# Announcing TensorE's loop-closing branch at the top of each attention iteration

### What is the reference?

```python
qgr, _ = jnp.linalg.qr(q)
kgr, _ = jnp.linalg.qr(k)
attn_grass = jnp.einsum('bhnd,bhmd->bhnm', qgr, kgr) ** 2 * grassman_scale
dots = jnp.einsum('bhnd,bhmd->bhnm', q, k)
attn_eucl = dots * scale
attn_riem = dots ** 2 * riem_scale
a = jnp.concatenate([attn_eucl, attn_riem, attn_grass], axis=1)
inv = (bn_gamma * jax.lax.rsqrt(bn_var + BN_EPS))[:, None, None]
a = (a - bn_mean[:, None, None]) * inv + bn_beta[:, None, None]
a = jnp.einsum('oc,bcnm->bonm', conv_w, a) + conv_b[None, :, None, None]
a = jax.nn.softmax(a, axis=-1)
out = jnp.einsum('bhnm,bhmd->bhnd', a, v)
```

### What does the change do?

The loop helper of the attention builds its loop through the general form, for the one engine that it is called for. On TensorE alone it asks for a hint of the back edge: at the top of each iteration the stream carries an announcement of the branch that closes the loop. The bodies are the same.

```diff
         def blocks(eng, body):
 
             body(0, True, False)
-            with eng.Fori(1, NB - 1) as blk:
+            with nc.Fori(1, NB - 1, engines=[eng.engine], hint_back_edge=eng.engine == mybir.EngineType.PE) as blk:
                 body(blk, False, False)
             body(NB - 1, False, True)
```

### What did one profiled run look like?

How to read it: one execution, slowest core, us unless ns; L and a number is a source line. 1 busy time by engine, 2 the same in 40 slices (tenths; PEclk the granted TensorE clock), 3 DMA queues, 4 the chain that set the end, 5 groups by cost and what they waited for, 6 DMA issues and landing times. The chain is left out here.

```text
span 5656.4 us, 172613 instructions
## 1 busy us (share of the span) xinstructions
PE 5150.6 (91%) x69132; PEld 3272.7 (58%) x69132; DVE 3805.0 (67%) x7594; ACT 3535.2 (62%) x5556; POOL 2547.5 (45%) x1653
## 2 busy tenths in 40 slices
PE   8814999999999999899999999999969999999999
PEld 5502565656566566566566565656646666666666
DVE  7784777777677777677777677767765555555554
ACT  2203877777777777777777777777744444444544
POOL 1141666666666666666666666666650000000000
PEclk9957999999999999999999999999989999999999
DMA  4527001000100100100100100010010000000000
GB/s 136 154 57 210 7 7 22 15 7 7 30 7 7 29 7 7 29 7 7 29 7 7 22 15 7 11 26 7 7 69 12 11 15 7 15 7 15 7 15 8
DMA packets 222718, 152.10 MB, mean 27 GB/s; under 512 B 161104, under 2 KB 202889, under 8 KB 216857
## 3 DMA queue, kind: packets, MB, share of 16 engines
q1 hardware_dynamic: 219592, 134.54, 9.3%
q0 software_dynamic: 1728, 6.29, 0.3%
q10 hardware_dynamic: 784, 1.41, 0.1%
HBM read 73.49 MB, written 51.90 MB: 22 GB/s over the span
## 5 line engine op out<-in xcount | busy, mean ns | idle before, releaser
L857 POOL TENSOR_TENSOR p_s_l<-p_dd,p_s_h 128x1024 f16<-128x1024 f32 x512 | 1093.5, 2136 | 962.1 <-DVE p_s_h L1007 962.1
L932 ACT ACTIVATE p_p<-p_ps_a,p_st 128x512 f32<-128x512 f32 x1024 | 705.3, 689 | 814.2 <-DVE p_st L1016 770.9
L859 POOL TENSOR_TENSOR p_s_l<-p_gg,p_s_h 128x1024 f16<-128x1024 f32 x512 | 1101.3, 2151 | 23.8 <-ACT p_gg L920 23.8
L1143 PE MATMUL p_ps_d<-p_keys,p_q_bd 128*32 128x512 f16 x12288 | 789.6, 392 | 31.7 <-DMA p_keys<-parts_d 31.4
L1059 DVE COPY p_pt<-p_ps_t 128x1024 f32<-128x1024 f32 x512 | 622.0, 1215 | 246.0 <-PE p_ps_t L1178 246.0
L1011 DVE TENSOR_REDUCE p_mx<-p_ps_a 128x1 f32<-128x512 f32 x1024 | 700.7, 684 | 115.8 <-PE p_ps_a L1164 115.8
L1143 PE MATMUL p_ps_g<-p_keys,p_q_bd 128*32 128x512 f16 x12288 | 762.4, 383 | 17.7 <-DMA p_keys<-parts_d 17.1
L1164 PE MATMUL p_ps_a<-p_s_h,p_mix_h 64*64 64x512 f16 x6144 | 611.0, 385 | 158.7 <-ACT p_gg L920 105.1
L1675 PE MATMUL p_ps_y<-p_w,p_g_hi 128*128 128x256 f16 x4096 | 683.2, 273 | 20.1 <-DVE p_o L1577 13.0
L1000 DVE TENSOR_TENSOR p_s_l<-p_ps_d,p_s_h 128x1024 f16<-128x1024 f32 x512 | 625.7, 1222 | 68.5 <-ACT p_s_h L914 67.0
L1657 PE MATMUL p_ps_h<-p_x_hi,p_w 128*128 128x512 f16 x2048 | 645.5, 387 | 0.0
(11 more groups left out here) (180 smaller groups left out, 7916.1 us busy)
## 6 DMA issues: line engine op xcount, KB each, us to landing
qr_qt<-parts_d SPq DMA_DIRECT2D x32, 512.0 KB, 8.4
p_q_bd<-parts_d SPq DMA_DIRECT2D x512, 32.0 KB, 2.2
p_keys<-parts_d SPq DMA_DIRECT2D x128, 128.0 KB, 3.3
all_h<-p_hc SPq DMA_DIRECT2D x64, 128.0 KB, 2.1
v_d<-p_vs SPq DMA_DIRECT2D x64, 128.0 KB, 2.0
parts_d<-p_qt_hi SPq DMA_DIRECT2D x32, 256.0 KB, 3.3
parts_d<-p_qt_lo SPq DMA_DIRECT2D x32, 256.0 KB, 3.8
parts_d<-qr_hi SPq DMA_DIRECT2D x16, 512.0 KB, 5.7
```

The costliest lines, as they stand in the source:

```text
L857: nc.gpsimd.tensor_tensor(s_l[:, k, 1], dd[:], s_h[:, k, 1], ALU.subtract).then_inc(rl_done.sem, 1)
L859: nc.gpsimd.tensor_tensor(s_l[:, k, 2], gg[:], s_h[:, k, 2], ALU.subtract).then_inc(gl_done.sem, 1)
L932: nc.scalar.activation(p[:, g % 2, x], ps_a[:, x], ACT.Exp, scale=1 / MX, bias=st[:, 0, g, x:x + 1], accum_out=st[:, 1, g, x:x + 1]).then_ ...
L1143: last_mm = pe.matmul(ps[c * 32:(c + 1) * 32, mh], q_bd[:, g // 4, kind * 4 + qp * 2 + hq].rearrange("p h m -> p (h m)")[:, 2 * (g % 4) + ...
```

### What were the times without the change?

| | before |
|---|---|
| time, median of 3 (lowest to highest) | 5643.58 us (5637.25 to 5651.05) |
| the profiled execution: its time, its span | 5658.2 us, 5656.4 us |
| busy in the span: PE, DVE, ACT, POOL | 5150.6 us (91%), 3805.0 us (67%), 3535.2 us (62%), 2547.5 us (45%) |
| matmuls, and all instructions | 69132, and 172613 |
| queue of instruction transfers | 590 packets, 9.67 MB |

### What was predicted before the run?

The prediction took TensorE to bound the attention, busy 52.39 of 54.73 us per iteration. From 157.0 us of waits it left 21 us, a gain of 136 us: 5643.6 - 136 = 5508 us, 5482 to 5590 in 8 of 10 cases.

### What happened to the run time?

Run time went down by 2.8%.

The kernel takes 5483.69 us in the median of four runs (5481.1 to 5486.21), where the kernel before took 5645.01 us (four runs, 5637.25 to 5651.05). The ratio is 0.9715 with a 95% interval of 0.9698 to 0.9732: 161.3 us less, 2.9%.

A forecast was written before the change was run, and what follows sets the result against it.

The forecast's parts named there:

- a fetch and not a wait for data: Gap ahead of a new iteration's first mixing on TensorE: claimed to be instruction refetch after the branch, 2.57 us each.
- six packets: TensorE's attention iteration: 1748 matmuls and weight loads estimated at about 98 KB of instructions, at 56 bytes each.
- predicted mechanism: Attention loop's back edge on TensorE: the first packet must be fetched again; announcing avoids standing still, a gain of 136 us.
- The strongest way to the other side: Rival at the back edge: announced six packets too early, target displaced, 0.2 us paid per iteration, 5656 us; slower 0.06.
- 0.35 us per edge: Allowance at each back edge for the taken branch and the announcement, about a seventh of the gap, 21 us in all.
- a ceiling: The 61 waits at TensorE's taken back edges, 105.1 + 51.9 = 157.0 us, from which the 21 us allowance was taken.
- given back: At the edge, other engines' results are a microsecond early, with over 9 us slack per iteration, so the gain should stay.

### Why was the prediction right, and what it had wrong?

**What is the main cause?** TensorE stood still for 2.57 us at each of the 61 taken branches of its attention loop, 157.0 us in all, because the loop's first instructions had to be fetched again: each time a packet of instructions began 0.9 to 1.5 us after the branch had. With the branch announced at the top it takes 232 ns instead of 3685, the 61 gaps are gone, and TensorE is busy for 52.31 of 52.31 us of an iteration. The time fell from 5645.0 to 5483.7 us.

**Was the gap a fetch and not a wait for data?** Yes, as predicted. The profile names releases by VectorE and ScalarE at this gap, but at the edge that was read all results for the mixing were there at 2052.43 us, a microsecond before TensorE had finished its scores (2053.41), and the mixing began at 2055.76. With two attention blocks per iteration and no announcement there were 30 gaps, as many as taken branches, though the seams between attention blocks stayed. And with a quarter of the multiplication by the values left out and nothing announced, moving TensorE's loop by 104 instructions alone changed the time by 171.2 us.

**How does the announcement work?** The prediction had it that the announced target is fetched again while the iteration's end still runs. In this kernel nothing is fetched again: the instruction queue moved 41 packets instead of 590, 9 fewer for each taken branch. The prediction had estimated an iteration at six packets, from 56 bytes per instruction, and had only the first fetched again at the branch. The 56 bytes divided one queue's bytes by all engines' instructions. By the trace TensorE runs 1817 instructions per iteration; unannounced they cost 9 packets of 16 KB or 256 instructions, the whole loop, which is 8 blocks of its own and the one behind them. The runs fit one account: the loop stays in the engine once it has been fetched, unless the block behind it is fetched too and displaces the first, after which all of them are fetched again in turn. No trace shows the displacing itself: it is inferred from the counts of packets. Announced only at the end of the iteration, the kernel still moved 590 packets and took 5659.7 us.

Two loops with the same 1753 instructions and no announcement, a quarter of the multiplication by the values left out, show that the number of blocks decides. Starting at a block's start, over 7 blocks, the kernel took 5477.7 us with 41 packets; starting 104 instructions into a block, over 8, it took 5648.9 us with 591. That 8 blocks are kept and a ninth is one too many agrees with the Trainium skill, "Runtime: NRT & Kernel Launch", section "Instruction fetch mechanics", which gives TensorE 128 KiB, 2048 instructions, refilled in blocks of 256. The same section warns that a taken branch out of a window of two pages forces a fetch; for TensorE this case's traces disagree. The experts' loop of 1308 instructions, over five blocks, was never announced, and its branch takes 215 ns in both kernels, with no instruction packet for most of the stage. In the kernel before:

```profile
L1326 PEldq COMPARE_BRANCH  x15: 83/215/238, 4285.6 to 5562.9; - x15
```

**Is the predicted mechanism then wrong?** It is not what removes the gaps in this kernel. The forecast only needed the gaps to go, by whatever way, and in that it was lucky. The predicted mechanism exists for longer loops. With two attention blocks per iteration, 15 blocks of instructions, the announcement left 15 packets per iteration in place of 16 and still removed the gaps: 5484.9 us against 5592.1 without it. The last of the 15 began about 4 us ahead of the branch. The strongest way to the other side, a target fetched at the announcement, too early, and displaced before the branch, does not occur even there.

**Which terms of the sum were off?** The prediction of 5508 us was 24 us too high, inside its range. It left 0.35 us per edge, 21 us, for the taken branch and the announcement. They cost TensorE nothing that shows: the announcement takes 31 ns, the branch 232, and matmuls issued ahead of the branch ran for 1.56 us more. And it called 157 us a ceiling; the medians fell by 161.3. The gaps also cost clock: behind one of them the granted clock was 0.57 over 3.4 us. In the profiled executions TensorE needs 17.8 us less without them for the same matmuls; by the medians it is about 4 us. Where the gaps came once in two blocks, without the announcement, each taken branch cost (5592.1 - 5484.9) / 30 = 3.57 us in the medians; in the profiles 2.47 us were the gap and 34.2 / 30 = 1.14 us longer matmuls.

**Was it given back?** No, as predicted. The busy time of the other three engines is as before within 4 us each, and the results for the mixing are still 0.9 us early at the edge that was read.

### What carries over to other kernels?

Look at the sequencer's row of a loop's closing branch: here 0.2 to 0.4 us meant that the loop's start was at hand, 3.4 to 3.7 us that it was fetched again behind the branch. Packets of the instruction queue in every iteration say that the loop does not stay, but not that the engine waits: announced, the loop of 15 blocks had 15 of them and no gap. Where TensorE paces the stage and its loop is close to or over what it keeps (here 8 blocks of 256 instructions), announce the branch at the top of the iteration. A loop that is only just too long can instead start at a block's start and be cut to leave a block to spare. The announcement at the end of the iteration was of no use. Suspect a fetch where a wait at a loop's first instruction comes as often as the branch is taken and is put down to engines that had long been done.

### What did the runs show of the hardware that was not expected?

- TensorE kept a loop of 8 blocks over 62 iterations without fetching it again (announced; 1818 instructions; 41 packets in the whole run). Moving a loop of 1753 by 104 instructions, from 7 blocks to 8 with no announcement, cost 9 packets per iteration and 171.2 us.
- With the loop announced but too long to stay (15 blocks), the packet that stands for its start began about 4 us before the branch, some 100 us behind the announcement.
- A gap of about 2.5 us behind more than 50 us of full work was followed in some places by a stretch at about the lower clock level. It is part of the price of such a gap. In the profiled executions it followed 9 of 61 gaps, with a busy time 17.8 us longer, and 22 of 30 gaps when they came half as often, with 34.2 us. Why it followed more of the rarer gaps is not settled.
- Leaving out a quarter of the multiplication by the values, estimated at 59 us, moved the time by no more than 6 us (5477.7 against 5483.7): TensorE's busy time fell by 48.4 us, and 42.6 us of that turned into a wait of the transposes for VectorE.
